# Larger copies of the triples, and a front in another order, in a compressed-interaction tower

### What is the reference?

```python
def _cin_layer(x_prev, x0, W, b):
    return jnp.einsum('bik,bjk,hij->bhk', x_prev, x0, W) + b[None, :, None]
x1 = _cin_layer(e, e, W1, b1)        # W1 128 x 26 x 26
x2 = _cin_layer(x1, e, W2, b2)       # W2 128 x 128 x 26
z = jnp.sum(jnp.concatenate([x1, x2], axis=1), axis=-1)   # 2048 x 256
h = jnp.concatenate([z, dense_ctx], axis=1)               # 2048 x 272
h = jnp.maximum(h @ W_top1 + b_top1, 0.0)                 # 512 wide
h = jnp.maximum(h @ W_top2 + b_top2, 0.0)                 # 256 wide
y = h @ W_top3
```

### Which lines change?

- The fields' slots in `et` and `bd` are put in another order (the first half, the lone products, the one, the second half), so that slots that are copied together lie side by side in `ps_t` and in `tt`. `first_two_out` makes three copies instead of five. `third_out` makes one copy of 64 rows and all 32 slots for each parity instead of four narrower ones.
- The kept rows of fields 8 to 12 are no longer packed into three slots by blocks of 32 rows: they are five pieces of their own (`cb_own`, with the kept rows of both halves in one slot). The sum over pieces has 31 of them instead of 29, and the copy of `cb_own` into turning order is gone.
- In the front, only the first block of tile 1 runs ahead of the turning of the weights; its second block follows that, and the sum of tile 0 begins ahead of the third block.
- `dense_weights`, which splits the dense rows of the top weights in bf16 parts, is cut in two, and its halves move from tile 2 to tiles 0 and 1 of VectorE's order.
- From tile 2 on, three pieces of the last tile's sum go between blocks 0 and 1, and two between blocks 2 and 3; the picking of tile s+2 goes ahead of `top2`.
- `ids_i` and `ids_h` lie in `prod[0]` instead of buffers of their own.

The hunks left out declare buffers and semaphores and change the addresses of `cb_own` in `fold_kept` and in the eviction of the base products.

```diff
--- before.py
+++ after.py
@@ -65,25 +65,28 @@
 PAIRS = 3 * PIECE
 
-C_ONE, C_B = HALF, HALF + 1
-C_LONE = FIELDS + 1
-COLS = C_LONE + NLONE
+C_LONE = HALF
+C_ONE = C_LONE + NLONE
+C_B = C_ONE + 1
+COLS = C_B + HALF
 AT_HALF = [0, C_B]
 
-S_0, S_1, S_OWN = 0, HALF + 1, 2 * (HALF + 1)
-OWN_SLOTS = 3
-OWN_BLOCKS = 2 * OWN_SLOTS
-OWN_FIRST = OWN_BLOCKS - (HALF - U0)
-S_E = S_OWN + OWN_SLOTS
-NSLOT = S_E + HALF + NLONE
-SLOT_ONE = [S_0, S_1 + HALF]
-N_PIECES = 2 * HALF + OWN_SLOTS
+S_0, S_1 = 0, HALF + 1
+OWNS = HALF - U0
+S_OWN = S_1 + COLS - OWNS
+NSLOT = S_1 + COLS + NLONE
+S_E = S_1 + C_B
+S_LONE = [S_1 + C_LONE, S_1 + COLS]
+SLOT_ONE = [S_0, S_1 + C_ONE]
+N_PIECES = 2 * HALF + OWNS
 
 SUM_ORDER = [*range(0, HALF), *range(2 * HALF, N_PIECES), *range(HALF, 2 * HALF)]
-MOVED_FROM = HALF + OWN_SLOTS
+MOVED_FROM = HALF + OWNS
+
+KEPT_ROWS = [KEPT_AT[1], PIECE + KEPT_AT[0]]
 
 TERMS_W = [(b - a) * (HALF - (b - a)) for a, b in GROUP_OF]
...
@@ -325,7 +323,7 @@
         MOVED = 16 * MOVES
         DENSE_TURNS = [range(t, t + 4) for t in range(0, TILES, 4)]
         pieces = [(cb_all[:, n, d, :], (S_0 + 1, S_1)[n] + d) for n in range(2) for d in range(HALF)]
-        pieces += [(cb_own_turned[:, i * P:(i + 1) * P], S_OWN + i) for i in range(OWN_SLOTS)]
+        pieces += [(cb_own[:, i, :], S_OWN + i) for i in range(OWNS)]
         CW_TURNS = [range(c, min(c + 4, N_PIECES)) for c in range(0, N_PIECES, 4)]
         LAST = TILES - 1
 
@@ -371,12 +369,12 @@
                 wait(sp, z_done, t - 1)
                 moved = [(gx[p][0:E_LOW * HALF, :], tt[p][0:E_LOW, S_E:S_E + HALF, :]),
                          (tt[p][PIECE:ONE_B_ROWS, SLOT_ONE[1], :], tt[p][E_AT:PIECE, S_0 + 1:S_0 + 1 + HALF, :]),
-                         (gx[p][E_LOW * HALF:GX_ROWS, :], tt[p][ONE_X:ONE_X + 1, S_E + HALF:S_E + HALF + NLONE, :])]
+                         (gx[p][E_LOW * HALF:GX_ROWS, :], tt[p][ONE_X:ONE_X + 1, S_LONE[0]:S_LONE[0] + NLONE, :])]
                 (low, low_rows, _), (high, high_rows, _) = lone_rows()
                 moved += [(tt[p][low_rows[0]:low_rows[1], S_1 + low[0]:S_1 + low[1], :],
-                           tt[p][0:E_LOW, S_E + HALF:S_E + HALF + NLONE, :]),
+                           tt[p][0:E_LOW, S_LONE[0]:S_LONE[0] + NLONE, :]),
                           (tt[p][high_rows[0]:high_rows[1], S_1 + high[0]:S_1 + high[1], :],
-                           tt[p][E_AT:PIECE, S_E:S_E + NLONE, :])]
+                           tt[p][PIECE + E_AT:P, S_LONE[1]:S_LONE[1] + NLONE, :])]
                 for to, of in moved:
                     sp.dma_start(to, of).then_inc(gx_ready[p], 16)
 
@@ -442,7 +440,7 @@
                 last = nc.vector.memset(et[p][:, :, C_ONE:C_ONE + 1], 1.0)
             last.then_inc(s_ones, 1)
             nc.vector.memset(cb_all[:, 1, :, 0:V_AT[1]], 0.0)
-            nc.vector.memset(cb_own[:, :, :, :], 0.0).then_inc(s_own0, 1)
+            nc.vector.memset(cb_own[:, :, :], 0.0).then_inc(s_own0, 1)
             for q in range(QUADS):
                 rows, own = slice(q * DIM, (q + 1) * DIM), q % SIDE
                 nc.vector.memset(side[rows, own:own + 1], 1.0)
@@ -481,17 +479,21 @@
             nc.vector.tensor_tensor(wpack_all, wpack_all, wpack_t, ALU.add).then_inc(s_packed, 1)
             one_hots(0, range(HOT_CHUNKS // 2, HOT_CHUNKS))
 
-            def dense_weights():
+            def dense_weights(i):
 
                 lower, last_part = slice(64, STACK_ROWS), slice(96, STACK_ROWS)
-                dve.wait_ge(s_wd, 16)
-                nc.vector.tensor_copy(wt1d[0:64, :], wd[0:64])
-                for i, (rows, left) in enumerate(((lower, lower), (lower, last_part))):
-                    nc.vector.tensor_copy(wt1d[rows, :], wd[rows]).then_inc(s_wparts, 1)
-                    dve.wait_ge(s_wparts, 2 * i + 1)
-                    nc.vector.tensor_tensor(wd[left], wd[left], wt1d[left, :], ALU.subtract).then_inc(s_wparts, 1)
-                    dve.wait_ge(s_wparts, 2 * i + 2)
-                nc.vector.tensor_copy(wt1d[last_part, :], wd[last_part]).then_inc(s_wparts, 1)
+                left = (lower, last_part)[i]
+                if i == 0:
+                    dve.wait_ge(s_wd, 16)
+                    nc.vector.tensor_copy(wt1d[0:64, :], wd[0:64])
+                else:
+                    dve.wait_ge(s_wparts, 2)
+                nc.vector.tensor_copy(wt1d[lower, :], wd[lower]).then_inc(s_wparts, 1)
+                dve.wait_ge(s_wparts, 2 * i + 1)
+                nc.vector.tensor_tensor(wd[left], wd[left], wt1d[left, :], ALU.subtract).then_inc(s_wparts, 1)
+                if i == 1:
+                    dve.wait_ge(s_wparts, 4)
+                    nc.vector.tensor_copy(wt1d[last_part, :], wd[last_part]).then_inc(s_wparts, 1)
 
             def slot_rows(d0, d1, at, count):
 
...
@@ -594,7 +596,7 @@
                 e = et[t % 2]
                 dve.wait_ge(et_done, 3 * t + 2)
                 nc.vector.tensor_tensor(
-                    e[:, :, C_LONE:COLS], e[:, :, C_B + LONE_COLS[0]:C_B + LONE_COLS[1]],
+                    e[:, :, C_LONE:C_ONE], e[:, :, C_B + LONE_COLS[0]:C_B + LONE_COLS[1]],
                     e[:, :, C_B + LONE:C_B + HALF].broadcast_to([P, DIM, NLONE]), ALU.mult).then_inc(et_done, 1)
 
             def products(t, h, n):
@@ -641,6 +643,7 @@
                     last.then_inc(prod_ready[h], 1)
 
             dve.wait_ge(s_dn_ps, len(DENSE_TURNS))
+            dve.wait_ge(s_ids_d, 16)
             for h in range(2):
                 for at in (PIECE_AT[1] + ONE_W - PIECE, PIECE_AT[2] + ONE_X):
                     last = nc.vector.memset(prod[h][:, :, at:at + 1], 1.0)
@@ -665,6 +668,7 @@
             dve.wait_ge(s_wz, 32)
             nc.vector.tensor_tensor(wz1[:, :, :], wz1[:, :, :], wz1_t, ALU.add).then_inc(s_wz_added, 1)
 
+            dense_weights(0)
             place_rows(0, 1)
             transposed(0, 1)
             lone_products(0)
@@ -676,6 +680,7 @@
             dve.wait_ge(s_own0, 1)
             dve.wait_ge(s_base_ev, FIELDS)
             fold_within(0)
+            dense_weights(1)
             place_rows(1, 0)
             fold_across(0)
             dve.wait_ge(s_fold, 1)
@@ -696,7 +701,6 @@
                 products(1, 1, n)
             one_hots(2)
             transposed(2, 0)
-            dense_weights()
             place_rows(2, 0)
             products(2, 0, 0)
             place_rows(2, 1)
...
@@ -786,29 +790,19 @@
                     wait(act, z_done, t - 1)
                 act.wait_ge(t_done[0], PARTS_OF[0] * t + g + 1)
                 samples = slice(g * GR, (g + 1) * GR)
-                own = U0 - OWN_FIRST
 
                 for row, rows, at, s0, c0, count in [
                         (0, P, 0, S_0, C_ONE, HALF + 1), (PIECE, PIECE, PIECE, S_1, 0, HALF),
-                        (0, BLOCK, 2 * BLOCK, S_OWN, own, OWN_SLOTS),
-                        (0, BLOCK, 3 * BLOCK, S_OWN, own + OWN_SLOTS, OWN_SLOTS),
-                        (BLOCK, BLOCK, BLOCK, S_E, C_LONE, NLONE)]:
+                        (0, PIECE, PIECE, S_OWN, U0, OWNS + NLONE)]:
                     last = copy_triples(t, 0, row, rows, at, s0, c0, count, samples)
                 last.then_inc(t_copied[0], 1)
 
             def third_out(t, h):
 
                 act.wait_ge(t_done[1], PARTS_OF[1] * t + h + 1)
-                own = C_B + U0 - OWN_FIRST
-                kept = KEPT_AT[1] // BLOCK * BLOCK
                 for odd in range(2):
-                    samples, first = slice(h * HR + odd, (h + 1) * HR, 2), odd * PIECE
-                    for row, rows, at, s0, c0, count in [
-                            (0, PIECE, 0, S_1, 0, HALF + 1),
-                            (kept, BLOCK, 0, S_OWN, own, OWN_SLOTS),
-                            (kept, BLOCK, BLOCK, S_OWN, own + OWN_SLOTS, OWN_SLOTS),
-                            (0, BLOCK, 0, S_E, C_B, HALF + NLONE)]:
-                        last = copy_triples(t, 1, first + row, rows, at, s0, c0, count, samples)
+                    samples = slice(h * HR + odd, (h + 1) * HR, 2)
+                    last = copy_triples(t, 1, odd * PIECE, PIECE, 0, S_1, 0, COLS, samples)
                 last.then_inc(t_copied[1], 1)
 
             def half_out(t, h):
@@ -854,11 +848,8 @@
                 half_out(0, h)
             for i in range(SIDE):
                 diagonal(1, i)
-            half_out(1, 0)
-
-            act.wait_ge(s_fold, 4)
-            copy(cb_own_turned.rearrange("p (s i c) -> p s i c", s=OWN_SLOTS, c=BLOCK), cb_own_blocks
-                 ).then_inc(s_own_turned, 1)
+            first_two_out(1, 0)
+
             for i, turn_pieces in enumerate(CW_TURNS):
                 act.wait_ge(s_cw_ps, i + 1)
                 bank = cw_bank[i % 2]
@@ -870,6 +861,8 @@
 
             act.dma_start(wt1[:, :, :], ap["wt1"]).then_inc(s_top, 16)
             act.dma_start(wt2[:, :, :], ap["wt2"]).then_inc(s_top, 16)
+            first_two_out(1, 1)
+            third_out(1, 0)
             half_out(1, 1)
```

(38 more changed lines are left out.)

### Where does the old version spend its time?

One profiled execution on the slowest core, in us unless ns is written; L12 is line 12 of the kernel. 1 busy time (PEld: TensorE's weight loads), 2 busy tenths in 40 slices (PEclk: granted clock), 3 DMA queues, 4 the chain that ended last, 5 costly groups with the idle time before them and its releaser, 6 DMA issues.

```text
span 479.9 us, 21441 instructions
## 1 busy us (share of the span) xinstructions
PE 400.4 (83%) x9121; PEld 369.8 (77%) x9121; DVE 341.4 (71%) x1514; ACT 330.8 (69%) x868; POOL 300.8 (63%) x295
## 2 busy tenths in 40 slices
PE   3974645597989899998989898989898999987987
PEld 2543635596979798888888897989797989886886
DVE  7868899777977777777786777677767786964000
ACT  2763554745868777777878686868586878797843
POOL 5877887777777777777777777777777750000000
PEclk9997575797999999999999999999999999999999
DMA  8701000142011111211121212121212110000000
GB/s 312 274 12 15 14 9 14 25 147 47 16 34 30 26 38 24 41 21 42 17 47 17 48 15 49 18 47 16 48 16 36 27 25 3 14 3 13 3 12 1
DMA packets 18975, 19.38 MB, mean 40 GB/s; under 512 B 5744, under 2 KB 17504, under 8 KB 18752
## 3 DMA queue, kind: packets, MB, share of 16 engines
q1 hardware_dynamic: 8928, 11.81, 8.4%
q0 software_dynamic: 9216, 4.74, 7.2%
q10 hardware_dynamic: 736, 1.47, 1.0%
HBM read 16.00 MB, written 0.04 MB: 33 GB/s over the span
## 4 chain that ended last, share of the span: by engine, by line
PE 44%; ACT 34%; issue 10%; DVE 6%; POOL 4%; DMA 1%; another core or an unknown queue 1%; ACTq 0%; DVEq 0%
ACT tt L734 32%; PE ps_t L933 23%; PE ps_s L950 9%; PE ps L1001 6%; POOL gathered L420 4%; PE ps_z L967 3%; DVE prod L623 2%; DVE prod L629 2%; DVE one_hot L434 1%; DVE et L583 1%; DMA idx_all<-in_idx 1%; DMA gathered<-in_tbl,idx_all 1%; PE ps L991 0%; ACT w2t L773 0%
## 5 line engine op out<-in xcount | busy, mean ns | idle before, releaser
L420 POOL DMA_INDIRECT gathered<-in_tbl,idx_all x288 | 300.0, 1042 | 90.4 <-issue 87.5
L734 ACT ACTIVATE tt<-ps_t 32x96 f32<-32x96 f32 (+5 forms) x592 | 237.2, 401 | 108.2 <-PE ps_t L933 96.7
L967 PE MATMUL ps_z<-tt,cw 128*128 128x128 f32 x928 | 111.0, 277 | 1.5 <-ACT late L825 1.5
L967 PEld LDWEIGHTS ps_z<-tt,cw 128*128 128x128 f32 x928 | 106.3, 192 | 5.1 <-issue 5.0
L623 DVE TENSOR_TENSOR prod<-et,ps_e 128x16 f32<-128x16 f32 (+3 forms) x832 | 94.9, 197 | 0.0
L933 PE MATMUL ps_t<-bd,prod 64*64 64x64 f32 x3072 | 61.7, 233 | 26.8 <-ACT tt L734 14.5
L629 DVE TENSOR_TENSOR prod<-et,ps_e 128x256 f32<-128x256 f32 (+4 forms) x224 | 80.9, 421 | 1.1
L933 PE MATMUL ps_t<-w2t,prod 64*64 64x64 f32 x3072 | 59.4, 227 | 26.5 <-ACT tt L734 15.3
L933 PEld LDWEIGHTS ps_t<-bd,prod 64*64 64x64 f32 x3072 | 56.5, 146 | 32.2 <-issue 19.1
L933 PEld LDWEIGHTS ps_t<-w2t,prod 64*64 64x64 f32 x3072 | 54.2, 140 | 31.8 <-issue 14.6
L571 DVE TENSOR_REDUCE gathered<-ps_s 128x128 f32<-128x384 f32 x32 | 17.9, 558 | 80.4 <-PE ps_s L950 75.5
(11 more groups left out here) (114 smaller groups left out, 286.1 us busy)
## 6 DMA issues: line engine op xcount, KB each, us to landing
gathered<-in_tbl,idx_all POOLq DMA_INDIRECT x288, 2.7
ids_b<-hot_ids SPq DMA_DIRECT2D x14, 256.0 KB
w2t<-in_w2t SPq DMA_DIRECT2D x2, 832.0 KB, 12.0
tt<-in_hot SPq DMA_DIRECT2D x1, 1280.0 KB, 12.4
late<-in_wt ACTq DMA_DIRECT2D x2, 512.0 KB
late<-tt SPq DMA_DIRECT2D x16, 58.5 KB
gathered<-in_wa SPq DMA_DIRECT2D x1, 842.0 KB, 6.0
tt<-in_wb SPq DMA_DIRECT2D x1, 842.0 KB, 8.0
```

Source lines behind the costliest of these rows:

```text
L420: pool.indirect_dma_start(out=gathered[:, b, f * DIM:(f + 1) * DIM], out_offset=None, in_=tables[f], in_offset=bass.IndirectOffsetOnAxis(a ...
L734: return nc.scalar.activation(dst, src, ACT.Copy)
L967: nc.tensor.matmul(z2_ps, cw[:, c, :], tt[p][:, pieces[c][1], :], start=(i == 0), stop=(i == N_PIECES - 1))
```

### What were the times without the change?

| | |
|---|---|
| median of 3 runs | 482.32 us (480.76 to 482.68) |
| profiled execution, its own time | 481.69 us |
| span in the profile | 479.9 us, 21441 instructions |
| PE / PEld busy | 400.4 us (83%) / 369.8 us (77%) |
| DVE busy | 341.4 us (71%) |
| ACT busy | 330.8 us (69%) |
| POOL busy | 300.8 us (63%) |
| chain that ended last, by engine | PE 44%, ACT 34%, issue 10%, DVE 6%, POOL 4% |

### What happened to the run time?

The edit saved 4.5% of the run time.

| | before | after |
|---|---|---|
| median, beside each other on one chip | 481.54 us (478.75 to 482.68) | 459.28 us (458.99 to 460.06) |
| ratio | | 0.9548 [0.9503, 0.9594] |
| span in the profile | 479.9 us | 458.2 us |
| PE / PEld busy | 400.4 / 369.8 us | 410.8 us (90%) / 376.8 us (82%) |
| DVE busy | 341.4 us | 342.1 us (75%) |

The account below looks back on a forecast made before the run. The prediction took TensorE's own work as the steady limit, but not alone (busy 89.97 us in 100). From 482.3 us it took 22.6 for the steady stage and 1.0 for the front: 458.7, so 459 us, 80% range 452 to 469.

Parts of the forecast that it names:

- 22.6 us gained in the steady stage: Steady stage: net 1.7 us saved a tile, over about 13.3 tiles.
- 1.0 us in the front: Front: TensorE's 5.7 us wait goes, against block 1's later place and 1.5 us of splitting; 1 us gained.
- The price of the copies: ScalarE, third-piece pass: 594+246+246+703 ns become one 64x1024 copy of 1.14 us, priced like the 128x1024 diagonal.
- ScalarE was to save 4 us of work a tile: ScalarE, steady stage: 0.35 us saved per block and 0.65 us per odd pass, four of each a tile.
- The step that failed in the steady stage: TensorE, steady stage: nearly all of 2.5 us of gaps a tile close, less 0.5 us for pieces; net 1.7 us.
- two more pieces of the sum: TensorE, steady stage: two added pieces at 0.24 us each cost 0.5 us a tile.
- The step that failed in the front: Front, TensorE's lost wait against block 1's move and VectorE's added splitting: 1 us gained.
- 5.7 us wait for the first weight eviction: Front, TensorE: this wait of 5.7 us goes.
- 1.5 us of dense splitting: Front, VectorE: about 1.5 us of dense splitting enters its early chain, counted against the gain.
- The limits behind: VectorE at 74.31, GpSimd at 76.31 us in 100; 18 gathers take 23.1 us a tile, about the new period.
- The way to slower: Gaps are handoffs shorter copies don't close, pieces cost 7.7 us, front loses 2 us: 492 us; chance of slower 0.03.

Follow-up runs that it names:

- the run cut by rows: Changed kernel with ScalarE's copies cut by rows to nearly their old length, new slots and orders kept: 481.28 us, 0.9972 of the kernel before.

### Why was the prediction right in its total and wrong in its parts?

The forecast was 459 us, made of 22.6 us gained in the steady stage and 1.0 us in the front. Measured were 459.28 us. The copies by which ScalarE takes each tile's output y out of PSUM divide the run: up to the first y, the front, 9.5 us were gained (138.4 to 128.9 us), and from the first to the fifteenth, the steady stage, 12.6 us (331.9 to 319.3 us). Two terms were mis-sized in opposite directions, and that their errors nearly cancelled was luck.

**Main cause: the shorter copies.** ScalarE's copies of the triples took 1.87 us behind an even block and 5.6 behind an odd one; the change made that 1.51 and 3.8 us. With only the copies put back to nearly their old length (1.94 and 5.38 us) and everything else as changed, the kernel took 481.28 us, 0.9972 [0.9928, 1.0016] of the kernel before. With the short copies it is 0.9548. So 4.2 of the 4.5% need the short copies. Not every part of a microsecond counts: with 1.62 and 4.3 us of copies the kernel took 456.9 us, 0.9506 [0.9434, 0.9577], no longer than with 3.8 us. The prediction had named this mechanism: TensorE's blocks wait for the copies of the block ahead, because they overwrite what the copies read.

**The price of the copies was right.** The new 64x1024 copy was priced at 1.14 us by a diagonal of as many elements, and took 1.14 us. ScalarE was to save 4 us of work a tile; its busy time fell from 75.15 x 0.2561 = 19.2 to 61.27 x 0.2447 = 15.0 us, 4.2 us less.

**The orders help only with short copies.** The sum's new places from tile 2 on are worth 6.6 us from first to fifteenth y when copies are short (325.9 to 319.3), and cost 5.0 us when they are long (332.4 to 337.4). The ratios say the same: 0.9663 to 0.9548, and 0.9873 to 0.9972. A likely reason, which was not tested by itself: ten pieces instead of 13 then lie behind block 1, where the copies last 5.4 us and TensorE's gap is 1.09 us (0.33 to 0.42 with the old order), and two pieces went to a place where nothing waits. The two parts of the change are thus not separate sums: short copies alone give 6.5 us there (332.4 to 325.9), the order alone loses 5.0, and both together give 13.1. These are differences of single traces, and two kernels with the same code from tile 2 on differ by 4.2 us there, so their sizes are rough.

**The step that failed in the steady stage: a net of 1.7 us a tile.** The forecast let nearly all gaps of TensorE close and set only 0.5 us for two more pieces of the sum against that. It came out as 1.14 us in the tile shown (25.61 to 24.47), and 1.2 us in the mean (25.23 to 24.04). The gaps closed nearly as forecast, from 2.57 to 0.54 us of idle time a tile. But TensorE's busy time rose by 0.89 us, not by the 0.5 us allowed. The term that the forecast left out lies in the first block of a tile and the picks behind it: 4.47 us before, 5.37 after (3.8 and 4.9 in the mean of tiles 3 to 14). Five small transfers a tile run at that moment. Without them, and without the waits on them, the same work took 3.29 us and the kernel 449.83 us, in one execution. The old waits had hidden part of this cost: with only the copies made long again the same block and picks take 4.22 us, 4.0 in the mean. So copies that get shorter close gaps, and lose a part of that in the next block. That the transfers cause it is shown, the path isn't.

**The step that failed in the front: 1 us.** The forecast let TensorE's 5.7 us wait for the first weight eviction go, and set against it the second block of tile 1, which moves behind the turned weights, and 1.5 us of dense splitting, as if VectorE had no slack there. The block cost nothing by its move. In its old place its matmuls took 2.84 us, at a granted clock of 0.50, behind a wait for copies:

```profile
79.17 2.84 PE L933 MATMUL ps_t<-w2t,prod 64*64 64x64 f32 x96 [1.95 <-ACT tt L734]
```

In the new one they took 1.63 us, at 1.00 and with no wait. The splitting came to 3.2 us in two halves, more than was forecast, and still cost VectorE's chain only some 0.4 us. In the VectorE timeline before, and then after, at the place where its second half went:

```profile
52.73 2.16 DVE L513 TENSOR_TENSOR late<-late,tt 128x26 f32<-128x26 f32 x13
56.28 0.56 DVE L571 TENSOR_REDUCE gathered<-ps_s 128x128 f32<-128x384 f32 x1 [1.39 <-PE ps_s L950]
```

```profile
51.77 2.16 DVE L515 TENSOR_TENSOR late<-late,tt 128x26 f32<-128x26 f32 x13
53.95 0.42 DVE L491 CAST wt1d<-gathered 48x512 bf16<-48x512 f32 x1
...
55.58 0.56 DVE L573 TENSOR_REDUCE gathered<-ps_s 128x128 f32<-128x384 f32 x1
```

VectorE had waited 1.39 us for the picks, and 1.6 us of splitting fill that: from the start of the folding to the end of that wait it is 3.55 us before and 3.81 after. The first half likewise fills a wait of 1.41 us. The folding of the weights, which now lets the turning start, ends at 77.7 us, and their first eviction begins at 78.88 instead of 88.02 us. The front's gain goes in steps, by the first y: 138.4 before, 136.7 with the change but long copies and both old orders, 131.3 with the front's new order as well, 128.9 us with all of the change. So the order of the front brings 5.4 us of the 9.5 with long copies in place, and the short copies with the new steady order 2.4. Of the first step, 1.7 us, 1.2 us were there before tile 1's first block (74.38 and 73.14 us), which varies as much from execution to execution.

**The limits behind held off.** GpSimd's gathers kept their pace, 78 in 100 us before and after, and did not become the limit of the changed kernel. They are the next one: without the five transfers GpSimd makes up 67% of the chain that ended last, where in the changed kernel TensorE has 77%.

**The way to slower** that the forecast gave most weight, that the gaps are handoffs that shorter copies don't close, is refuted: with the copies back at about their old length, gaps of 0.67, 0.26 and 1.09 us on ScalarE came back.

**What stays open.** With long copies and both old orders, so with only the new slots, the 31 pieces, no copy of `cb_own` and the moved splitting, the kernel took 479.56 us, 0.9924 [0.9876, 0.9971]. What brings these 0.8% was not found.

### What carries over to other kernels?

Where blocks of TensorE share one PSUM buffer, set the copies behind a block against the work that TensorE has until the next; what is longer is the gap, and placing more work between paid here only once the copies were about as short. Ask also what runs beside the block that then starts earlier. When an experiment is to restore an old cost, read that cost in its trace before you read its time: cutting copies by columns restored 0.5 of 1.8 us, and the times alone spoke for the wrong cause. A total that comes out right proves no split; mark two points of the run (here the first and the fifteenth output) and compare each stretch, and look at an early point as well, to see how far two executions are apart before the change begins to count.

### What did the runs show of the hardware?

- **ScalarE's neighbouring copies overlap, if they stay on the same rows.** Copies of 448, 96, 96, 96 and 288 elements of the same 64 partitions took 1.29 us together, where their durations sum to 1.77 us: (1.77 - 1.29) / 4 = 0.12 us of overlap at each seam. Copies that change partitions did not: in the kernel before, the 32x96 copies followed each other at 0.25 us, their full duration, and in the run cut by rows two 32x320 copies came 0.43 us apart, their full duration. The Trainium skill, ScalarE: Activation LUTs, What ACT_TABLE_LOAD costs, states that back-to-back ACTIVATEs overlap by about 93 ns; the copies of the same rows agree with about that, the others don't.
- **What merging copies is worth.** Cutting one 1024-element copy in five by columns cost 1.29 - 1.14 = 0.15 us, but cutting it by rows (64x640 and two of 32x384) cost 0.77 + 0.51 + 0.51 - 1.14 = 0.65 us, as the 384 columns are then passed twice. The Trainium skill, Perfetto Trace Analysis, Optimizing Scalar/DVE Operations, advises larger operations where an engine is saturated. Here ScalarE was at 75% and the larger copies still brought the gain, because they stood in front of TensorE; and most of what was saved is columns that are no longer passed twice, not the count of instructions.
- **Small transfers inside SBUF slow TensorE.** With five of them a tile running, 96 matmuls of a block took 3.2 us (272.84 to 276.05), and without them 1.66 us (one execution), at the same granted clock of 1.00.
